# A state-space block with a routed mixture of eight experts: two low weight halves formed on GpSimd, and the carry, prefix, products and norm of half A ahead of half B's

## The diff under test

1. Products, prefix and carry are split by halves (64 partitions each) and all of A's are issued first on DVE; `ends` of tile 1 is copied by DVE and no longer by POOL. PE adds A's products, signals, then adds B's. DVE's order then mixes B's products with A's statistics.
2. Both `Z1` tiles of A are made by DVE; POOL's order of the roots goes half by half; the load of the table that holds Silu goes ahead of the squares; `Xc` goes up to before the gate.
3. `w1_hi` of experts 6 and 7 is made by ACT after the stores of expert 3, `w1_lo` of the two by a POOL subtraction; PE's four matmuls for them and ACT's two copies go away.
4. `skipT` goes ahead in ACT's and PE's order; the numbers of warming matmuls change from (7, 1, 2, 3, 0, 8) to (7, 1, 2, 2, 3, 0, 5, 4).
5. At the end, the `bn_stats` of half B go ahead of the wait for the squares of half A.

```diff
@@ -434,20 +436,23 @@
             pool.tensor_scalar(b1l[:], b1[:, :, 1, :], 1.0, 1.0, ALU.add, ALU.mult).then_inc(b1_done, 1)
             pool.wait_ge(b1_done, 2)
             pool.wait_ge(levels_done, 2)
-            for q in (1, 2):
-                pool.tensor_copy(ends[:, q - 1, :], K[quad(q), 0:4, C]).then_inc(ends_done, 1)
-                pool.wait_ge(ends_done, q)
+            pool.tensor_copy(ends[:, 1, :], K[quad(2), 0:4, C]).then_inc(ends_done, 1)
+            pool.wait_ge(ends_done, 1)
             pool.wait_ge(step_done, 2)
             pool.tensor_copy(carry[quad(2), :], after[:, 0, :]).then_inc(third_carry, 1)
             pool.wait_ge(third_carry, 1)
             for i in range(PAIRS):
                 rstd(1, tiles(i), i + 1)
-            for i in range(PAIRS):
                 rstd(2, tiles(i), PT * (i + 1))
             rstd_plain(1, 2)
 
             pool.wait_ge(gap_done, 1)
             pool.tensor_tensor(odds[:], euler[:], gap[:], ALU.pow).then_inc(odds_done, 1)
+
+            for e in range(FORMED, NE):
+                pool.wait_ge(late_round, e - FORMED + 1)
+                pool.tensor_tensor(w1_lo[:, e, :], w1_s[:, e, :], w1_hi[:, e, :].bitcast(F32),
+                                   ALU.subtract).then_inc(late_low, 1)
 
 
             for i in range(PAIRS):
...
@@ -510,16 +515,16 @@
 
             w1_high(0)
             w1_high(1)
-            w1_high(2)
-            w1_low(0)
-            w1_low(1)
-            act.wait_ge(s_done, 1)
-            act.activation(near[:].rearrange("p r (c l) -> p r l c", l=L), S[:, 0:2, :, :],
-                           ACT.Identity).then_inc(near_done, 1)
             act.wait_ge(zT_ready, 1)
             act.wait_ge(dcol_done, 1)
             act.activation(skipT[:], bank[:, ZT, :], ACT.Identity, bias=dcol[:, 1:2],
                            scale=dcol[:, 0:1]).then_inc(skip_done, 1)
+            w1_high(2)
+            w1_low(0)
+            act.wait_ge(s_done, 1)
+            act.activation(near[:].rearrange("p r (c l) -> p r l c", l=L), S[:, 0:2, :, :],
+                           ACT.Identity).then_inc(near_done, 1)
+            w1_low(1)
             w1_high(3)
             act.activation(token[:].rearrange("p r c l -> p r l c"), S[:, 2:4, :, :], ACT.Identity).then_inc(token_done, 1)
             w1_low(2)
...
@@ -541,12 +544,6 @@
             y_squares(1)
             y_squares(2)
             y_squares(3)
-            act.preload_act_table_set("silu_and_others")
-            w1_low(7)
-            act.wait_ge(rs_done[2], 1)
-            act.wait_ge(x1u_done, PT)
-            act.activation(Z1[:, PT - 1, :], X1u[:, PT - 1, :], ACT.Identity,
-                           scale=rs[:, 2, 1, PT - 1:PT]).then_inc(z1_second, 1)
             act.wait_ge(z1T_done, 1)
             act.activation(tT_hi[:, tile_cols(0)], turned_tile(0), ACT.Identity,
                            scale=norm_scale).then_inc(thi_done[0], 1)
...
@@ -590,6 +589,9 @@
                 else:
                     for k, h in unit_order(e):
                         store_whole(e, k, h)
+                if e == SPLIT:
+                    for late in range(FORMED, NE):
+                        act.activation(w1_hi[:, late, :], w1_s[:, late, :], ACT.Identity).then_inc(late_round, 1)
                 if e == ROUTED:
                     act.wait_ge(wtsT_ready, 1)
                     act.activation(wtsT[:], bank[0:3 * TT * NE, MISC, 0:P], ACT.Identity).then_inc(wtsT_done, 1)
...
@@ -746,52 +750,42 @@
                 d *= 2
 
 
-            dve.tensor_copy(carry[quad(1), :], K[quad(0), 0:2, C]).then_inc(carry_done, 1)
-            negate(C // 2)
-            old = K[quad(0), 0:2, C]
-            for q in (1, 2):
+            def carry_part(q, old):
                 end, part_ = ends[:, q - 1, :], after[:, q - 1, :]
-                new = after[:, 0, :] if q == 1 else carry[quad(3), :]
-                dve.wait_ge(ends_done, q)
-                link(dve.scalar_tensor_tensor(part_, old, end[:, 2:3], end[:, 0:2], ALU.mult, ALU.add))
+                loose(dve.scalar_tensor_tensor(part_, old, end[:, 2:3], end[:, 0:2], ALU.mult, ALU.add))
+                return chain[0]
+
+            def carry_step(q, old, new, part_seen):
+                end, part_ = ends[:, q - 1, :], after[:, q - 1, :]
+                settle(part_seen)
                 dve.scalar_tensor_tensor(new[:, 0:1], old[:, 1:2], end[:, 3:4], part_[:, 0:1],
                                          ALU.mult, ALU.subtract, reverse1=True).then_inc(step_done, 1)
                 dve.scalar_tensor_tensor(new[:, 1:2], old[:, 0:1], end[:, 3:4], part_[:, 1:2],
                                          ALU.mult, ALU.add).then_inc(step_done, 1)
                 dve.wait_ge(step_done, 2 * q)
-                old = new
-            dve.wait_ge(carry_done, 1)
-            dve.wait_ge(third_carry, 1)
-            settle()
-
-
-            cre, cim = carry[:, 0:1], carry[:, 1:2]
+
+            def over_steps(planes, n):
+                return planes.rearrange("p r (c o) -> p r c o", o=1).to_broadcast([n, 1, C, L])
+
             B = K[:, :, 0:C]
-            loose(dve.scalar_tensor_tensor(G[:], B[:, 2:4, :], cre, B[:, 0:2, :], ALU.mult, ALU.add))
-            settle()
-            link(dve.scalar_tensor_tensor(G[:], B[:, 4:1:-2, :], cim, G[:], ALU.mult, ALU.add))
-
-
-            def over_steps(planes, n):
-                return planes.rearrange("p r (c o) -> p r c o", o=1).to_broadcast([P, n, C, L])
-
-            dve.wait_ge(token_done, 1)
-            dve.tensor_tensor(m1[:], token[:, 0:1, :, :].to_broadcast([P, 2, C, L]), over_steps(G[:], 2),
-                              ALU.mult).then_inc(far_done, 1)
-            for r in range(2):
-                dve.tensor_tensor(m2[:, r:r + 1, :, :], token[:, 1:2, :, :], over_steps(G[:, 1 - r:2 - r, :], 1),
-                                  ALU.mult).then_inc(far_done, 1)
-
-
-            for j in range(TT):
-                loose(dve.tensor_scalar(Xc[:, j, :], X[:, j, :], mv[:, 0, j, 0:1], None, ALU.subtract))
+            HALVES = (slice(0, 2 * NS), slice(2 * NS, P))
+
+            def prefix_re(i):
+                p = HALVES[i]
+                loose(dve.scalar_tensor_tensor(G[p], B[p, 2:4, :], carry[p, 0:1], B[p, 0:2, :], ALU.mult, ALU.add))
+
+            def prefix_im(i):
+                p = HALVES[i]
+                loose(dve.scalar_tensor_tensor(G[p], B[p, 4:1:-2, :], carry[p, 1:2], G[p], ALU.mult, ALU.add))
+
+            def product(i, m, r):
+                p = HALVES[i]
+                plane, g = (0, r) if m is m1 else (1, 1 - r)
+                dve.tensor_tensor(m[p, r:r + 1, :, :], token[p, plane:plane + 1, :, :], over_steps(G[p, g:g + 1, :], 2 * NS),
+                                  ALU.mult).then_inc(far_done[i], 1)
 
             def y_var(i):
 
-                if i == 0:
-                    dve.wait_ge(y_done, 1)
-                    link(dve.bn_stats(st[:, 1, 0, :], y_tile(0)))
-                    link(dve.bn_aggr(mv[:, 1, 0, :], st[:, 1, 0, :]))
                 dve.wait_ge(squares_done, (1, TT - 1)[i])
                 dve.tensor_scalar(var[:, 1, 1, tiles(i)], mv[:, 1, tiles(i), 1], EPS, None,
                                   ALU.add).then_inc(var_done[1], 1)
...
@@ -842,19 +836,50 @@
                 dve.tensor_scalar(tT_hi[:, tile_cols(j)], turned_tile(j), norm_scale, None,
                                   ALU.mult).then_inc(thi_done[j // PT], 1)
 
+            first_end, second_end = K[quad(0), 0:2, C], after[:, 0, :]
+            dve.tensor_copy(carry[quad(1), :], first_end).then_inc(carry_done, 1)
+            negate(C // 2)
+            link(dve.tensor_copy(ends[:, 0, :], K[quad(1), 0:4, C]))
+            dve.wait_ge(carry_done, 1)
+            prefix_re(0)
+            seen = carry_part(1, first_end)
+            settle(seen - 1)
+            prefix_im(0)
+            carry_step(1, first_end, second_end, seen)
+            settle()
+            dve.wait_ge(token_done, 1)
+            product(0, m1, 0)
+            product(0, m1, 1)
+            dve.wait_ge(ends_done, 1)
+            seen = carry_part(2, second_end)
+            product(0, m2, 0)
+            product(0, m2, 1)
+            carry_step(2, second_end, carry[quad(3), :], seen)
+            dve.wait_ge(third_carry, 1)
+            prefix_re(1)
+            dve.wait_ge(y_done, 1)
+            link(dve.bn_stats(st[:, 1, 0, :], y_tile(0)))
+            prefix_im(1)
+            link(dve.bn_aggr(mv[:, 1, 0, :], st[:, 1, 0, :]))
+            product(1, m1, 0)
             y_var(0)
             y_cov(0)
+            product(1, m1, 1)
             y_cov(1)
             var_base(0)
-            y_var(1)
+            product(1, m2, 0)
+            product(1, m2, 1)
+
+
             second_var(0)
             first_sum(0)
+            second_norm(0, pair(0))
+            y_var(1)
             y_cov(2)
-            second_norm(0, (0,))
-            y_cov(3)
             dve.wait_ge(z1T_done, PT)
```

(88 more changed lines are left out.)

## The computation

```python
xn = layernorm(x)                                  # (512, 128) per core
a = sigmoid(log_gamma) * tanh(LN(xn) @ Wa.T + ba)  # 32 states
a_hat = fft(a); a_hat *= sigmoid(2 * (1 - |a_hat|))
u_hat = fft(LN(xn) @ WB.T + bB)
h_hat = scan(h = a_hat * h + u_hat, over the 512 tokens)
y = real(ifft(h_hat)) @ WC.T + bC + D_skip * xn
x1 = x + layernorm(y)
z1 = layernorm(x1)
t = z1 * rsqrt(mean(z1 * z1)) * norm_scale
w = softmax of the two highest of (t @ gate_w + gate_b), at their experts, else 0
for e in range(8):
    g, l = (t @ w1[e] + b1[e]) even, odd columns   # 128 -> 2 x 256
    hidden = min(g, 7) * sigmoid(1.702 * min(g, 7)) * (clip(l, -7, 7) + 1)
    moe += w[:, e] * (hidden @ w2[e] + b2[e])
out = x1 + layernorm(z1 + moe)
```

## The kernel as it stood

| | before |
|---|---|
| time, median of 3 runs (lowest to highest) | 76.47 us (75.16 to 76.76) |
| the profiled execution's own time; its span on the slowest core | 75.16 us; 73.4 us |
| spans of the eight cores | 71.8 to 73.4 us |
| busy PE / DVE / ACT / POOL | 65.6 (89%) / 55.7 (76%) / 46.3 (63%) / 14.2 us (19%) |
| chain that ended last, by engine | PE 66%, DVE 20%, ACT 4%, POOL 3%, issue 2% |

### Profiler output for the unedited kernel

How to read it: one execution, slowest core, us unless ns; L and a number is a source line. 1 busy time by engine, 2 the same in 40 slices (tenths; PEclk the granted TensorE clock), 3 DMA queues, 4 the chain that set the end, 5 groups by cost and what they waited for, 6 DMA issues and landing times.

```text
span 73.4 us, 1380 instructions; the slowest of 8 cores (71.8 to 73.4 us)
## 1 busy us (share of the span) xinstructions
PE 65.6 (89%) x440; PEld 51.4 (70%) x440; DVE 55.7 (76%) x231; ACT 46.3 (63%) x101; POOL 14.2 (19%) x35
## 2 busy tenths in 40 slices
PE   5999999995999995999999999999999999999200
PEld 2388587461853731989999798799898898999100
DVE  0174554799999987849999999999329778898870
ACT  3552447998989695399999953910863918600730
POOL 5453607500010082205232000000000000000240
PEclk9999999999999999999999999999999999999995
DMA  0559898707800000000000000000000000000004
GB/s 2 160 158 142 237 281 269 272 6 228 353 4 0 0 0 0 0 4 9 0 0 0 0 0 4 0 0 9 0 0 0 0 0 0 0 0 0 0 3 140
DMA packets 3032, 4.19 MB, mean 57 GB/s; under 512 B 497, under 2 KB 1874, under 8 KB 2898
## 3 DMA queue, kind: packets, MB, share of 16 engines
q1 hardware_dynamic: 2738, 4.01, 18.9%
q10 hardware_dynamic: 288, 0.10, 0.6%
HBM read 3.85 MB, written 0.26 MB: 56 GB/s over the span
## 4 chain that ended last, share of the span: by engine, by line
PE 66%; DVE 20%; ACT 4%; POOL 3%; issue 2%; DVEq 0%; POOLq 0%
PE bank L1173 17%; PE bank L1125 11%; PE bank L1131 10%; PE bank L1126 10%; PE bank L999 6%; POOL rs L411 3%; PE bank L1021 3%; PE bank L1031 2%; PE bank L1091 2%; DVE q L725 1%; DVE acc L929 1%; ACT spare L604 1%; DVE q L727 1%; PE bank L1005 1%; DVE p L695 1%
## 5 line engine op out<-in xcount | busy, mean ns | idle before, releaser
L561 ACT ACTIVATE glu<-bank,b1g 128x256 f32<-128x256 f32 (+1 forms) x22 | 12.3, 614 | 10.8 <-PE bank L1131 10.8
L1125 PE MATMUL bank<-tT_hi,w_hi 128*128 128x256 f32 (+1 forms) x44 | 15.1, 345 | 0.5 <-DVE tT_hi L842 0.4
L1173 PEld LDWEIGHTS bank<-w_s,lin 128*128 128x128 f32 x128 | 14.9, 192 | 0.7 <-issue 0.3
L1173 PE MATMUL bank<-w_s,lin 128*128 128x128 f32 x128 | 15.2, 275 | 0.0
L1126 PE MATMUL bank<-tT_hi,w_lo 128*128 128x256 f32 (+1 forms) x44 | 14.6, 333 | 0.0
L1131 PE MATMUL bank<-tT_lo,w_hi 128*128 128x256 f32 (+1 forms) x44 | 14.5, 334 | 0.0
L411 POOL TENSOR_TENSOR rs<-var,half 128x2 f32<-128x2 f32 x8 | 5.6, 702 | 38.2 <-DVE var L985 30.2
L562 ACT ACTIVATE lin<-bank,b1l 128x256 f32<-128x256 f32 (+1 forms) x22 | 12.3, 611 | 0.1
L865 DVE SCALAR_TENSOR_TENSOR lin<-glu,lin 128x512 f32<-128x512 f32 (+1 forms) x12 | 10.4, 870 | 0.4
L1125 PEld LDWEIGHTS bank<-tT_hi,w_hi 128*128 128x128 f32 x44 | 8.3, 188 | 1.6 <-DVE tT_hi L842 0.6
L929 DVE SCALAR_TENSOR_TENSOR acc<-bank,wts,acc 128x128 f32<-128x128 f32 x32 | 9.1, 344 | 0.2
(11 more groups left out here) (171 smaller groups left out, 92.3 us busy)
## 6 DMA issues: line engine op xcount, KB each, us to landing
w_s<-in_w SPq DMA_DIRECT2D x8, 256.0 KB, 6.3
w_s<-in_w SPq DMA_DIRECT2D x1, 1024.0 KB, 6.3
X<-in_x SPq DMA_DIRECT2D x2, 128.0 KB, 2.5
third_s<-in_third SPq DMA_DIRECT2D x1, 220.0 KB, 3.6
b_blocks<-in_b SPq DMA_DIRECT2D x12, 4.0 KB
second_s<-in_second SPq DMA_DIRECT2D x1, 128.0 KB, 2.2
out<-fin SPq DMA_DIRECT2D x1, 128.0 KB, 1.9
out<-fin SPq DMA_DIRECT2D x1, 64.0 KB, 1.7
```

What stands on the lines that cost most here:

```text
L561: return act.activation(dst, src, ACT.Silu, bias=b1g[:, e, h:h + 1], scale=ALPHA)
L1125: pe.matmul(dst, w1_hi[:, e, c], tT_hi[:, t], start=True, stop=False)
L1173: last = pe.matmul(to, lin[:, e, h, tile_cols(j)], w2_s[:, e, h * D:(h + 1) * D], start=(h == 0), stop=(h == HB - 1))
```

## A guess before measuring

Until the first expert a chain over VectorE, TensorE, ScalarE and GpSimd was taken to bind, then TensorE, almost without a gap until 66.5 us. Terms -0.4 + 0.4 summed near zero: 76.3 us, range 75.3 to 77.1.

## Measured

Slower: a run takes 5.0% more time than it did.

| | before | after |
|---|---|---|
| time, median of 12 runs (lowest to highest) | 75.39 us (74.10 to 76.76) | 79.71 us (78.03 to 81.28) |
| ratio to before, 95% interval | | 1.050 (1.039 to 1.062) |
| profiled execution: time, span of its slowest core | 75.16, 73.4 us | 80.92, 79.1 us |
| median span of the eight cores | 72.2 us | 74.75 us |

A forecast was written before the change was run, and what follows sets the result against it.

The forecast's parts named there:

- GpSimd's two subtractions: Low halves of experts 6 and 7 in the dense part: said to have ten microseconds and be hidden, costing nothing.
- The delay of the turned weights: Dense part: two ScalarE roundings of 0.62 us end them at 44.43 us, TensorE waits, about 0.4 us given back.
- The gain in the front: Ahead of the experts: first expert starts at about 28.85 instead of 29.25 us, 0.4 us gained.
- how much earlier A's y comes: Front, with A's products first: A's y ready some 1.1 us earlier.
- what B's work costs between it and A's second variance: VectorE in the front: B's prefix and four products, 0.2 to 0.3 us each, leave A's second variance 0.4 us earlier.
- The end: After the dense part: second root waits behind the first (1.50 us for two), so earlier statistics bring nothing.

## Review

### Why the prediction was wrong

The prediction said: 0.4 us gained ahead of the experts, 0.4 us given back in the dense part, 76.3 us, no change. The kernel takes 79.7 us against 75.4 us, and the ratio is 1.050 (1.039 to 1.062).

**The main cause is a cost that the sum left out: GpSimd's two subtractions of 128x512 hold up VectorE.** On every core at the full clock they lengthened the stretch from the first expert to the last matmul from 38.98 to 41.08 us. The prediction called them hidden, since the low halves are needed only ten microseconds later. It asked when their results are due, and not what VectorE does meanwhile. The clamp and the product of expert 3 went from 0.69 and 1.23 to 1.78 and 2.20 us beside them, the first sum came 2.1 us late, and TensorE, which before had reached that point with no wait, waited 1.6 us for it. With the low halves formed by TensorE and ScalarE again, that stretch fell to 38.99 us and the time to 1.012 (0.993 to 1.031) of before. With the late low halves alone added to the kernel before, the stretch was 41.06 to 41.08 us and the time 1.033 (1.018 to 1.047). With the subtractions moved by one wait to after the first sum the stretch was 39.24 us and the time 1.016 (1.003 to 1.028), and it was the clamp of expert 4 that took 1.75 instead of 0.69 us.

The rows fit blocking better than slowing by a share: after, the clamp ends 0.55 us and the product 1.08 us after the subtraction that it met, close to their undisturbed 0.69 and 1.23 us; and with the subtractions moved, the four sums of expert 0, which take one input from a PSUM bank, took the same 1.12 us beside a subtraction as before without one. The Trainium skill says this in "SBUF — State Buffer", section "Who interferes with whom": VectorE and GpSimd share one pair of ports as an exclusive lock, taken for a whole instruction, by `tensor_scalar` in a two-port mode and by VectorE instructions with two SBUF inputs against a GpSimd instruction that reads SBUF. By that rule the clamp, if it runs in a two-port mode, and the product wait and the sums from PSUM do not, and the trace agrees on all three; the mode of the clamp is not seen in it.

**The delay of the turned weights was sized rightly.** The prediction had ScalarE's two extra roundings make the bias matmul about 0.4 us late; it was 0.34 us late. It is not a term of its own in the outcome, though: VectorE's delay covers it. With the subtractions moved away 0.26 us remain (39.24 against 38.98 us), and this delay is the likely cause.

**The gain in the front failed at two terms: how much earlier A's y comes, and what B's work costs between it and A's second variance.** A's y came 0.77 us earlier where the prediction had 1.1: TensorE began half A's matmuls 0.87 us earlier, but the 16 of half A took as long as all 32 before (1.16 to 1.25 us against 1.17). A's variance then came only 0.03 us earlier, and the second variance 0.65 us later instead of 0.4 us earlier. So between A's y and the second variance 1.42 us were added, where the prediction had let them be 0.7 (1.1 earlier at the one, 0.4 at the other). Its own price of 0.2 to 0.3 us for each of B's five instructions there (a prefix and four products) gives 1.0 to 1.5 us, so the sum was too small by its own rows. Measured, each such instruction between two dependent steps takes VectorE about 0.3 us, and when A's first root was ready (24.61 us on a typical core) two more products of B still stood ahead of `cross`, the first step of the second variance, at 25.42 us. The first expert began 0.75 us later, not 0.4 us earlier. With the low halves formed as before and A's statistics put ahead of B's products, `cross` came 5.25 instead of 6.13 us after the scan's end, which shows that the order made that part; the first expert did not follow (9.0 to 9.8 instead of 8.8 us), because A's transposes then stood behind B's matmuls on TensorE and A's evacuations behind B's squares.

**The end was as forecast.** Last matmul to the end is 5.1 to 5.2 us before and 5.1 to 5.5 us after; the earlier statistics brought nothing.

**The clock was left out, and is a second cause that the runs bound but do not settle.** In the changed kernel TensorE is idle more of the time ahead of the first expert: in the 8 us that lead up to it, it was busy for 5.66 us, and for 7.07 us before (core 2 in both). It is idle again in its wait for the first sum. Stretches of core 0 after (columns: stretch, length, busy PE, PEld, DVE, ACT, POOL, then PEclk, DMA share, GB/s):

```profile
24.00:26.00 2.00, 1.34 (x16) 0.96 (x16) 1.80 (x12) 0.00 (x0) 0.71 (x1) 1.00 0.00 0
26.00:28.00 2.00, 1.82 (x12) 0.69 (x8) 1.51 (x9) 0.75 (x5) 1.01 (x2) 0.87 0.00 0
28.00:34.00 6.00, 5.56 (x26) 5.49 (x26) 2.77 (x13) 3.06 (x8) 1.09 (x2) 0.50 0.01 1
34.00:44.00 10.00, 10.00 (x75) 9.39 (x74) 8.96 (x37) 9.64 (x24) 2.53 (x2) 0.99 0.01 2
...
49.00:55.00 6.00, 3.96 (x21) 3.93 (x21) 5.15 (x13) 0.78 (x2) 0.00 (x0) 0.72 0.00 0
```

From about 27.5 to 34 us the granted clock is 0.50, that is 1.2 of 2.4 GHz, and it falls once more after TensorE's wait for the first sum. Core 0 needs 45.35 us from the first expert to the last matmul where core 2 needs 41.08, so both falls cost it 4.3 us. Core 2 has the same waits at the full clock, so the waits alone do not decide it. Counted over all core executions (for the kernel before, over the 18 executions run beside the experiments), those with a mean clock under 0.95 are:

| kernel | TensorE busy in the 8 us ahead of the first expert (one typical core) | wait of 1.6 us in the middle | under 0.95 |
|---|---|---|---|
| before | 7.07 us | no | 0 of 144 |
| changed | 5.66 us | yes | 18 of 96 |
| changed, subtractions after the first sum | 5.79 us | no | 2 of 32 |
| before, late low halves alone | 7.08 us | yes | 0 of 32 |
| changed, low halves put back | 6.71 us | no | 0 of 32 |
| changed, ten more ones-matmuls (warming matmuls) in the front | 7.30 us | yes | 0 of 32 |
| changed, five more | 6.90 us | yes | 8 of 48 |
| low halves put back, A's statistics first | 5.09 us | no | 14 of 32 |

The wait in the middle with a full front lowered no core, and a thin front without the wait lowered some, so the front is the better candidate. The row with five more ones-matmuls does not fit: its eight are at 0.88 to 0.90, in twos or fours on one die, a kind that makes up eight of the changed kernel's 18; the other kind, 0.93 to 0.95, did not occur in it. What makes one core of an execution fall and not another stays open. The Trainium skill, "TensorE: Matmul & The Clock Gate", section "Part 1: The HAM clock gate (the "warmup" mystery)", ties the clock to how busy TensorE has recently been; by that rule thinner work ahead can lower it, and the rows of the table agree in direction, but for the one with five more.

The account: 2.10 us in the dense part and 0.75 us ahead of it are 2.85 us on a typical core; the ratio of 1.050 is 3.8 us. About 1 us is left, for which cores at a lower clock are the candidate. In 8 of the 12 executions of the changed kernel the slowest core was one of those 18; with them left out, the median span of the slowest core falls from 77.9 to 76.4 us. By this estimate from the spans they add 1.5 us to the median of all executions, which was 4.3 us longer than before, 2.85 of it accounted for. In the other 4 the slowest core had a mean clock of 0.989 to 0.997. That filling the front gives this time back is not shown: with five more ones-matmuls the median was 79.84 us, and with ten the first expert came 0.75 us later still and the ratio was 1.037 (1.018 to 1.056).

### What to carry to other kernels

Work given to GpSimd is not free because its result is due late: ask what VectorE runs in that time, and put it beside sums from PSUM or a stretch in which VectorE has slack, not beside clamps or products between SBUF tensors that something waits for. A split into halves pays only if the first half is ahead in every queue on its path, and a product of the other half between two dependent small steps costs its full time on the path. Where matmuls had been taken out of TensorE's idle time ahead of the dense part, some cores ran part of it at half clock, which none did before; so compare the granted clock of all cores.

### What the runs showed of the hardware

- A GpSimd subtraction of 128x512 took 1.27 us when it began beside VectorE's sums from PSUM or ahead of a clamp, and 1.58 and 1.75 us (the changed kernel's two) when it began while VectorE was in a product or clamp of SBUF tensors. A VectorE clamp of 128x1024 (0.69 us) that started inside it took 1.75 to 1.78 us, in each of the five kernels with the subtractions.
- TensorE's 32 small matmuls (32 rows each) over four row groups took 1.17 us before; 16 over the two row groups of half A, 1.16 to 1.25 us. Half the matmuls did not take half the time, and not for want of products: on core 6 of the profiled execution these were ready 0.9 us ahead of the first matmul, and the 16 took 1.16 us.
- Two cores of one execution had the same instructions at the same distances up to the first Z1 tile (7.41 us behind the scan's end), and one ran at full and one at half clock from 28 to 34 us.
- A mean clock of 0.96 can come from the start alone: in one core of the kernel with the subtractions moved (mean 0.961) the granted clock was 0.86 in the first 10 us and 0.95 from 10 to 16 us, then 1.00 until TensorE's last matmul.
